# Attention block on eight cores: the scores for the row maxima in two PSUM banks at once, and one DVE reading for both

## The chip, the cores and the metric

The kernel runs on the eight cores of one Trainium2 chip, one image of the batch on each; the cores exchange nothing. The metric is the device time of the slowest core in microseconds. Each core has TensorE (PE in the profile, its weight loads PEld), VectorE (DVE), ScalarE (ACT), GpSimd (POOL) and SyncE (SP, which only issues DMAs here). Every engine takes its instructions in the order in which the program lists them; an instruction that waits for a semaphore holds up all behind it on that engine.

## The reference

An attention block with a residual, per image: `x` is 1024 tokens by 768 channels.

```python
h = gn(x)                                        # 32 groups
qkv = h @ qkv_w + qkv_b                          # 12 heads of 64
q, k = rope(q), rope(k)
attn = softmax((q * 64 ** -0.5) @ k.T)           # 1024 x 1024 per head
out = (attn @ v) @ proj_w + proj_b
return x + out
```

Softmax subtracts the maximum of each row of scores. The maximum is over all 1024 keys, one number for each query and head. It needs no great accuracy, since any number near it cancels out of the quotient.

## The kernel before

Channels lie on partitions. Products that need more than the fast float type gives are split into a high and a low part (`xn_hi`, `xn_lo`; `p_hi`, `p_lo`), and several matmuls are added up. Heads are worked in six *pairs* (0 to 5). A pair has four *units*: two heads, and for each two halves of 512 queries. A unit has eight *steps*, one for each 128 keys, so a pair has 32 steps, numbered 0 to 31.

In step i, PE does the following, in this order: two matmuls of scores for step i + 2 (`scores`, into one of three `st` banks); the *y jobs* of the step; a piece of the projections of the next pair, by a table (`X_PLAN`); row jobs; and two matmuls that multiply probabilities with V (`values`, into `u1` and `u2`). ACT takes two exponentials of each `st` bank; DVE subtracts them to get the low part (`p_low`, L804); POOL adds up the probabilities over the keys. PE's next scores wait for the low part of three steps before.

The maxima are worked one unit ahead of their use, as y jobs, in the two PSUM banks of `by`. There are three kinds. A *max* job (`mx` in the table `Y_PLAN`) is one matmul that puts 128 queries by 512 keys of scores in a bank; DVE reads it (`maximum`, L825) and writes the negative maximum to `maxes`. A unit has eight of them: four blocks of 128 queries by two halves of the keys. After the eighth DVE merges the two halves of each block (L832) to `neg_m`. A *row* job (L1107) turns `neg_m` into a row, which ACT copies into the operands of the scores (`minus_max_row`, L649); the scores of that unit wait for it. A *sum* job (L1111, L1112) adds the sums of probabilities over partitions; ACT copies its row out (`hi_sum_row`, L661).

The order of the y jobs is written out by hand in `Y_PLAN`, by step, and is the same for every pair. Job n of the whole list uses bank n modulo 2 (`y_bank`), each bank has its own semaphores `y_done` and `y_free`, and PE waits before job n for the reader of job n - 2. The first unit's eight max jobs come earlier, between the matmuls that project the queries of the second pair.

Two other things matter below. In steps 4 and 29 PE transposes V into `bx`, ACT copies its high part (L643) and DVE its low part (L818). In the last pair DVE splits the attention output in steps 1, 3, 4 and 6 (`att_low`, L856), while POOL splits the output weights (L571) between its own sums (L523, L528, L541).

Of the kernel before, what the change touches and what calls it, by code (L numbers as in the profile page):

```python
# [13 lines left out]
D = C // H  # L14
P = 128
# [4 lines left out]
Q = 512  # L20
# [96 lines left out]
for _i, _jobs in {  # L117
    0: [mx(0, 1, 0), mx(0, 1, 1)], 1: [mx(0, 1, 2), mx(0, 1, 3)], 2: [mx(0, 1, 4), mx(0, 1, 5)],
    3: [mx(0, 1, 6), mx(0, 1, 7)], 4: [row(0, 1)], 5: [mx(1, 0, 0)], 6: [("sum", -1)], 7: [mx(1, 0, 1)],
    8: [mx(1, 0, 2)], 9: [mx(1, 0, 3), mx(1, 0, 4)], 10: [mx(1, 0, 5)], 11: [mx(1, 0, 6), mx(1, 0, 7)],  # L120
    12: [row(1, 0)], 13: [("sum", 0), mx(1, 1, 0)], 14: [mx(1, 1, 1)], 15: [mx(1, 1, 2), mx(1, 1, 3)],
    17: [mx(1, 1, 4), mx(1, 1, 5)], 19: [mx(1, 1, 6), mx(1, 1, 7)], 20: [row(1, 1)], 23: [("sum", 1)],
    25: [mx(0, 0, 0, 1), mx(0, 0, 1, 1)], 26: [mx(0, 0, 2, 1), mx(0, 0, 3, 1)],
    27: [mx(0, 0, 4, 1), mx(0, 0, 5, 1)], 28: [mx(0, 0, 6, 1), mx(0, 0, 7, 1)], 29: [("sum", 2), row(0, 0, 1)],
}.items():
    Y_PLAN[_i] = _jobs
# [48 lines left out]
def build(nc, xT, wqkv, bqkv, ropeT, wp, bp, out):  # L175
# [12 lines left out]
    with ExitStack() as ctx:  # L188
# [41 lines left out]
        maxes, neg_m = sb("maxes", [P, 4, 2]), sb("neg_m", [P, 4], f32r)  # L230
# [45 lines left out]
        last_sum_bank = y_bank(("sum", LAST_UNIT))[0]  # L276
# [19 lines left out]
        y_done, y_free = [sem("y_done0"), sem("y_done1")], [sem("y_free0"), sem("y_free1")]  # L296
# [9 lines left out]
        negm_done = sem("negm_done")  # L306
# [27 lines left out]
        def _(sp):  # L334
# [31 lines left out]
            def sums_to_columns(unit):  # L366

                sp.wait_ge(lorow_done, unit + 1)
                bank, n_before = y_bank(("sum", unit))
                sp.wait_ge(y_free[bank], n_before + 1)  # L370
# [106 lines left out]
        def _(pool):  # L477
# [33 lines left out]
            def add_up(p, i):  # L511
# [18 lines left out]
                if r == 3:  # L530
                    pool.wait_ge(acc_done, unit * 3 + 3)
                    if unit:

                        bank, n_before = y_bank(("sum", unit - 1))
                        pool.wait_ge(y_done[bank], n_before + 1)
                    g.tensor_tensor(acc_sum[:], acc[:, 0], acc[:, 1], ALU.add).then_inc(fold_done, 1)
# [50 lines left out]
        def _(act):  # L587
# [40 lines left out]
            def round_qk(e, o):  # L628
                act.wait_ge(add_done[o], HALVES * (e + 1))
                if e:  # L630
# [4 lines left out]
                    act.wait_ge(negm_done, (e - 1) * UNITS + 2)  # L635
# [9 lines left out]
            def minus_max_row(job):  # L645
                _, e, h, half = job
                bank, n_before = y_bank(job)
                act.wait_ge(y_done[bank], n_before + 1)
                a.copy(qb[h][D:D + 1, half * Q:half * Q + Q], by[D:D + 1, bank]).then_inc(y_free[bank], 1)  # L649
# [6 lines left out]
            def hi_sum_row(unit):  # L656
                bank, n_before = y_bank(("sum", unit))
                act.wait_ge(y_done[bank], n_before + 1)
                rows_free(unit)
                r = SUM_ROWS[0]  # L660
                a.copy(t1(unit)[r:r + 1, :], by[r:r + 1, bank]).then_inc(y_free[bank], 1)  # L661
# [10 lines left out]
            def split_sum(unit):  # L672
                act.wait_ge(fold_done, unit + 1)
                if unit:
                    bank, n_before = y_bank(("sum", unit - 1))
                    act.wait_ge(y_done[bank], n_before + 1)
# [104 lines left out]
        def _(dve):  # L781
# [39 lines left out]
            def maximum(job):  # L821
                i = job[4]
                bank, n_before = y_bank(job)
# [88 lines left out]
            for i in range(8):  # L912
                if i == 4:
# [45 lines left out]
            bank, n_before = y_bank(("sum", LAST_UNIT))  # L959
            dve.wait_ge(y_done[bank], n_before + 1)  # L960
            for n, (part, cut) in enumerate(quarters):
                dve.wait_ge(lastlow_done, n + 1)
                v.tensor_tensor(last_low[part, :], by[part, bank, cut], last_low[part, :], ALU.add).then_inc(lastden_done, 1)
# [23 lines left out]
        def _(pe):  # L987
# [56 lines left out]
            def scores(p, i):  # L1044
                u, k = divmod(i, KT)
                h, half, n = u // HALVES, u % HALVES, p * TILES + i
                if k == 0:
# [4 lines left out]
                    bank, n_before = y_bank(("row", p, h, half))  # L1052
                    pe.wait_ge(y_free[bank], n_before + 1)
# [8 lines left out]
            def values(p, i):  # L1062
# [16 lines left out]
                if unit == LAST_UNIT:  # L1079
                    bank, n_before = y_bank(("sum", unit))  # L1080
                    if k == 0:
                        pe.wait_ge(y_free[bank], n_before)
                    m = t_.matmul(by[:, bank], ones[:], p_hi[:, k], start=k == 0, stop=k == KT - 1)
                    if k == KT - 1:
                        m.then_inc(y_done[bank], 1)

            def y_job(j):

                bank, n_before = y_bank(j)
                if n_before:  # L1090
                    pe.wait_ge(y_free[bank], n_before)
                if j[0] == "max":
# [7 lines left out]
                    qt, kh = half * 4 + i // 2, i % 2  # L1100
# [147 lines left out]
```

## Time and profile before

| | |
|---|---|
| median of three runs (lowest, highest) | 529.84 us (529.75, 531.32) |
| the profiled execution, its own time | 531.23 us |
| its span from first to last instruction, slowest core | 529.5 us |
| spans of the eight cores | 525.3 to 529.5 us |
| mean granted TensorE clock | 0.984 to 0.990 of full |

The trace is that of core 3, the slowest. The page's times are busy times; the views used below are the list of waits (who stood, and whose instruction ended the wait), groups of instructions by line and shape, and the timeline. A row of the timeline gives the start in us, the length in us, engine, line, operation, output and inputs, and how many instructions are merged in it (x2); in brackets the idle time before it and what ended it. A matmul's length is that of its whole passage; matmuls overlap, and the next one on 512 columns can start 0.23 us later.

### The profile page before, as it was taken

To read this page: it belongs to the slowest core of one execution; us is meant where nothing else is said; L and a number is where in the kernel's file an instruction comes from. 1 tells how busy PE (TensorE), PEld (TensorE's weight loads), DVE (VectorE), ACT (ScalarE), POOL (GpSimd) and SP (SyncE) were. 2 spreads that over 40 slices of the span, in tenths; PEclk is the share of its full clock that TensorE was granted. 3 is DMA by queue.
4 is the path that set the end of the run, shared out by engine and by line. 5 is a ranking of instruction groups with operands and counts; after the bars stand their busy time and mean duration, and the time that the engine had idled before them with its cause. 6 is when DMAs were issued, how large, how long until landed. Compare 5 with 4: busy or idle time off the path is not lost.

```text
span 529.5 us, 7023 instructions; the slowest of 8 cores (525.3 to 529.5 us)
## 1 busy us (share of the span) xinstructions
PE 477.8 (90%) x2086; PEld 371.6 (70%) x2086; DVE 420.1 (79%) x625; ACT 348.7 (66%) x606; POOL 360.4 (68%) x271
## 2 busy tenths in 40 slices
PE   0399999989999999999899999999999728999997
PEld 0288578666887777887778877788777416877785
DVE  5666579988788988779888898878898798575665
ACT  0442368878778687877788697777877928454630
POOL 5100039997769998698998599986989964535620
PEclk9999999999999999999999999999999958999999
DMA  8626721330622335214324235062145632200006
GB/s 208 199 59 141 177 71 30 81 81 21 151 70 71 87 74 121 79 40 121 71 61 110 71 89 121 21 150 70 42 107 172 132 127 107 72 4 1 20 12 238
DMA packets 24229, 48.72 MB, mean 92 GB/s; under 512 B 9344, under 2 KB 9344, under 8 KB 24192
## 3 DMA queue, kind: packets, MB, share of 16 engines
q1 hardware_dynamic: 24192, 48.28, 35.3%
q8 instruction: 17, 0.28, 0.2%
q14 instruction: 20, 0.16, 0.1%
HBM read 19.80 MB, written 3.19 MB: 43 GB/s over the span
## 4 chain that ended last, share of the span: by engine, by line
PE 66%; DVE 12%; issue 9%; ACT 8%; DMA 3%; POOL 1%; SPq 1%; ACTq 0%; DVEq 0%; POOLq 0%
PE bx L996 16%; PE by L1101 7%; PE bx L1014 7%; PE u L1077 6%; PE st L1058 6%; PE st L1059 6%; PE u L1071 6%; PE st L996 4%; DVE maxes L825 3%; DMA att<-xT 2%; ACT st L612 2%; DVE p_lo L804 2%; DVE raw_k L810 2%; PE by L1107 2%; PE st L1014 2%
## 5 line engine op out<-in xcount | busy, mean ns | idle before, releaser
L611 ACT ACTIVATE p_hi<-st 128x512 fp32r<-128x512 f32 x192 | 114.9, 598 | 86.7 <-PE st L1059 84.5
L804 DVE TENSOR_TENSOR p_lo<-st,p_hi 128x512 fp32r<-128x512 f32 x192 | 130.7, 683 | 22.6 <-ACT st L612 21.8
L528 POOL TENSOR_TENSOR acc<-acc,p_hi 128x512 f32<-128x512 f32 x92 | 126.5, 1396 | 27.8 <-ACT p_hi L611 23.1
L825 DVE TENSOR_REDUCE maxes<-by 128x1 f32<-128x512 f32 x192 | 124.7, 683 | 25.3 <-PE by L1101 25.2
L612 ACT ACTIVATE st<-st 128x512 f32<-128x512 f32 x192 | 114.5, 596 | 0.0
L523 POOL TENSOR_TENSOR acc<-p_hi 128x512 f32<-128x512 f32 x46 | 62.9, 1386 | 49.3 <-ACT p_hi L611 49.3
L1077 PE MATMUL u<-p_lo,vs 128*128 128x512 f32 x192 | 77.9, 406 | 5.2 <-DVE p_lo L804 3.7
L1071 PE MATMUL u<-p_hi,vs 128*128 128x512 f32 x192 | 77.7, 405 | 1.5 <-issue 1.5
L1058 PE MATMUL st<-qa,ka 128*128 128x512 f32 x192 | 76.2, 397 | 2.6 <-ACT qb L649 2.6
L1101 PE MATMUL by<-ka,qa 128*128 128x512 f32 x184 | 65.2, 408 | 13.6 <-DVE maxes L825 13.1
L1059 PE MATMUL st<-qb,kb 128*128 128x512 f32 x192 | 75.7, 394 | 0.0
L996 PE MATMUL bx<-xn_hi,w_hi 128*128 128x512 f32 x174 | 68.5, 394 | 0.2 <-DVE w_lo L793 0.2
L996 PE MATMUL bx<-xn_lo,w_hi 128*128 128x512 f32 x174 | 68.3, 392 | 0.0
L996 PE MATMUL bx<-xn_hi,w_lo 128*128 128x512 f32 x174 | 68.2, 392 | 0.0
L1101 PEld LDWEIGHTS by<-ka,qa 128*128 128x128 f32 x184 | 35.0, 190 | 28.5 <-DVE maxes L825 20.8
L1077 PEld LDWEIGHTS u<-p_lo,vs 128*128 128x128 f32 x192 | 36.7, 191 | 18.4 <-DVE p_lo L804 7.6
L541 POOL TENSOR_TENSOR sum_lo<-acc_sum,sum_hi 128x512 fp32r<-128x512 f32 x23 | 31.1, 1351 | 22.1 <-ACT sum_hi L677 21.8
L1058 PEld LDWEIGHTS st<-qa,ka 128*128 128x128 f32 x192 | 36.4, 190 | 11.8 <-issue 4.7
L1071 PEld LDWEIGHTS u<-p_hi,vs 128*128 128x128 f32 x192 | 36.6, 191 | 9.6 <-issue 3.2
L1059 PEld LDWEIGHTS st<-qb,kb 128*128 128x128 f32 x192 | 36.4, 189 | 8.0
L996 PEld LDWEIGHTS bx<-xn_hi,w_hi 128*128 128x128 f32 x174 | 32.7, 188 | 8.6 <-ACT raw_k L625 0.7
L996 PEld LDWEIGHTS bx<-xn_hi,w_lo 128*128 128x128 f32 x174 | 32.7, 188 | 7.1
(211 smaller groups left out, 802.8 us busy)
## 6 DMA issues: line engine op xcount, KB each, us to landing
w_raw<-wqkv SPq DMA_DIRECT2D x16, 384.0 KB, 3.7
ka<-k_hi SPq DMA_DIRECT2D x24, 256.0 KB, 4.3
att<-xT SPq DMA_DIRECT2D x6, 512.0 KB, 9.4
rot<-raw_q SPq DMA_DIRECT2D x48, 64.0 KB, 2.0
qa<-q_hi SPq DMA_DIRECT2D x12, 256.0 KB, 3.0
qb<-q_hi SPq DMA_DIRECT2D x12, 256.0 KB, 3.7
qa<-raw_q SPq DMA_DIRECT2D x12, 256.0 KB, 4.3
kb<-raw_k SPq DMA_DIRECT2D x12, 256.0 KB, 4.4
```

Source lines behind the costliest of these rows:

```text
L523: m = g.tensor_tensor(acc[:, j], p_hi[:, j], p_hi[:, 2 + j], ALU.add)
L528: m = g.tensor_tensor(acc[:, j], acc[:, j], p_hi[:, 2 * r + j], ALU.add)
L611: a.activation(p_hi[:, k], st[:, n % ST], ACT.Exp, scale=SCALE).then_inc(hi_done, 1)
L612: a.activation(st[:, n % ST], st[:, n % ST], ACT.Exp, scale=SCALE).then_inc(exp_done, 1)
L804: v.tensor_tensor(p_lo[:, n % (KT // 2)], st[:, n % ST], p_hi[:, i % KT], ALU.subtract).then_inc(lo_done, 1)
L825: v.tensor_reduce(maxes[:, i // 2, i % 2:i % 2 + 1], by[:, bank], AX.X, ALU.max, negate=True).then_inc(y_free[bank], 1)
L996: return t_.matmul(bank, wt[:, t * P:t * P + P], xt[:, t * N + half * Q:t * N + half * Q + Q], start=i == 0, stop=i == PROD - 1)
L1058: t_.matmul(st[:, n % ST], ka[h][:, key], qa[h][:, qs], start=True, stop=False)
L1059: t_.matmul(st[:, n % ST], kb[h][:, key], qb[h][:, qs], start=False, stop=True).then_inc(st_done, 1)
L1071: t_.matmul(u1[:], vs[h][:, k, 0:2 * D], p_hi[:, k], start=k == 0, stop=k == KT - 1)
L1077: t_.matmul(u2[:], vs[h][:, k, D:3 * D], p_lo[:, n % (KT // 2)], start=k == 0, stop=k == KT - 1).then_inc(pv_done, 1)
L1101: m = t_.matmul(by[:, bank], queries[:, qt * P:qt * P + P], keys[:, kh * Q:kh * Q + Q], start=True, stop=True)
```

## The change

A max job fills both banks now: two matmuls, 128 queries by all 1024 keys. One DVE instruction reads both banks and writes the negative maximum of the block straight to `neg_m`; the merging instruction and `maxes` are gone. A unit has four max jobs instead of eight, and `Y_PLAN` is shorter: steps 8 and 10 have none, and the third unit's first one stands in step 14 rather than 13. Sum jobs always use bank 0 and row jobs bank 1. There is one `y_done`, one `y_free` for max and row jobs, and a `sum_free` for sum jobs. Before a max job PE waits for all jobs ahead of it to be read; before a sum job for all max, row and sum jobs ahead of it; before a row job for all max and row jobs.

```diff
-    0: [mx(0, 1, 0), mx(0, 1, 1)], 1: [mx(0, 1, 2), mx(0, 1, 3)], 2: [mx(0, 1, 4), mx(0, 1, 5)],
...
+    5: [mx(1, 0, 0)], 6: [("sum", -1)], 7: [mx(1, 0, 1)], 9: [mx(1, 0, 2)], 11: [mx(1, 0, 3)], 12: [row(1, 0)],
...
+SUMS_BEFORE = {j: sum(i[0] == "sum" for i in Y_ORDER[:n]) for j, n in Y_AT.items()}
+OTHERS_BEFORE = {j: n - SUMS_BEFORE[j] for j, n in Y_AT.items()}
+def y_bank(job):
+    return {"sum": 0, "row": 1}[job[0]]
...
             def maximum(job):
                 i = job[4]
-                bank, n_before = y_bank(job)
-                dve.wait_ge(y_done[bank], n_before + 1)
-                v.tensor_reduce(maxes[:, i // 2, i % 2:i % 2 + 1], by[:, bank], AX.X, ALU.max,
-                                negate=True).then_inc(y_free[bank], 1)
-                if i == 7:
-
-                    dve.wait_ge(y_free[bank], n_before + 1)
-                    bank, n_before = y_bank((*job[:4], 6))
-                    dve.wait_ge(y_free[bank], n_before + 1)
-                    v.tensor_reduce(neg_m[:], maxes[:], AX.X, ALU.min).then_inc(negm_done, 1)
+                dve.wait_ge(y_done, Y_AT[job] + 1)
+                v.tensor_reduce(neg_m[:, i:i + 1], by[:].rearrange("p a q -> p (a q)"), AX.X, ALU.max,
+                                negate=True).then_inc(y_free, 1)
...
             def y_job(j):
 
-                bank, n_before = y_bank(j)
-                if n_before:
-                    pe.wait_ge(y_free[bank], n_before)
+                if OTHERS_BEFORE[j]:
+                    pe.wait_ge(y_free, OTHERS_BEFORE[j])
+                if j[0] != "row" and SUMS_BEFORE[j]:
+                    pe.wait_ge(sum_free, SUMS_BEFORE[j])
...
-                    qt, kh = half * 4 + i // 2, i % 2
-                    m = t_.matmul(by[:, bank], queries[:, qt * P:qt * P + P], keys[:, kh * Q:kh * Q + Q],
-                                  start=True, stop=True)
+                    qt = half * 4 + i
+                    for kh in range(HALVES):
+                        m = t_.matmul(by[:, kh], queries[:, qt * P:qt * P + P], keys[:, kh * Q:kh * Q + Q],
+                                      start=True, stop=True)
```

On PE, in steps 5 and 6 of a middle pair, before (`by<-ka,qa` is the max job of step 5, `by<-sum_hi,ones` the sum job of step 6, `u` the values, `st` the scores):

```order
L1101 MATMUL by<-ka,qa 128x512 [waits set1_k_load,set1_q_load,y_free1]
L1071 MATMUL u<-p_hi,vs 128x512 [waits hi_done]
L1077 MATMUL u<-p_lo,vs 128x512 [waits lo_done]
L1058 MATMUL st<-qa,ka 128x512 [waits y_free0,kb0_load,lo_done,set0_k_load,set0_q_load]
L1059 MATMUL st<-qb,kb 128x512
L1111 MATMUL by<-sum_hi,ones 128x512 [waits sumlo_done,y_free0]
L1112 MATMUL by<-sum_lo,ones 128x512
```

and after:

```order
L1092 MATMUL by<-ka,qa 128x512 [waits set1_q_load,set1_k_load,sum_free,y_free]
L1092 MATMUL by<-ka,qa 128x512
L1060 MATMUL u<-p_hi,vs 128x512 [waits hi_done]
L1066 MATMUL u<-p_lo,vs 128x512 [waits lo_done]
L1047 MATMUL st<-qa,ka 128x512 [waits y_free,kb0_load,lo_done,set0_k_load,set0_q_load]
L1048 MATMUL st<-qb,kb 128x512
L1101 MATMUL by<-sum_hi,ones 128x512 [waits sumlo_done,sum_free,y_free]
L1102 MATMUL by<-sum_lo,ones 128x512
```

The max job has one matmul more, and the sum job, which waited for the other bank's readers alone, waits for `y_free` of all jobs ahead of it, that max job's among them.

On PE at the end of a unit, steps 28 and 29, before (`bx<-ident,raw_v` is the transpose of V):

```order
L1101 MATMUL by<-ka,qa 128x512 [waits y_free0]
L1101 MATMUL by<-ka,qa 128x512 [waits y_free1]
L1071 MATMUL u<-p_hi,vs 128x512 [waits hi_done]
L1077 MATMUL u<-p_lo,vs 128x512 [waits lo_done]
L1058 MATMUL st<-qa,ka 128x512 [waits lo_done]
L1059 MATMUL st<-qb,kb 128x512
L1111 MATMUL by<-sum_hi,ones 128x512 [waits sumlo_done,y_free0]
```

and after:

```order
L1092 MATMUL by<-ka,qa 128x512 [waits sum_free,y_free]
L1092 MATMUL by<-ka,qa 128x512
L1060 MATMUL u<-p_hi,vs 128x512 [waits hi_done]
L1066 MATMUL u<-p_lo,vs 128x512 [waits lo_done]
L1047 MATMUL st<-qa,ka 128x512 [waits lo_done]
L1048 MATMUL st<-qb,kb 128x512
L1101 MATMUL by<-sum_hi,ones 128x512 [waits sumlo_done,sum_free,y_free]
```

Two matmuls with a bank and a wait each have become two behind one wait, and nothing else changes place.

On DVE in steps 4 to 8 of a middle pair, before (`vs<-bx,vs` is the low part of V, `p_lo` the low part of the probabilities, `w_lo` a weight split):

```order
L818 TENSOR_TENSOR vs<-bx,vs 128x8x64 [waits vhi_done]
L804 TENSOR_TENSOR p_lo<-st,p_hi 128x512 [waits pv_done,exp_done]
L825 TENSOR_REDUCE maxes<-by 128x1 [waits y_done1]
L804 TENSOR_TENSOR p_lo<-st,p_hi 128x512 [waits pv_done,exp_done]
L793 SCALAR_TENSOR_TENSOR w_lo<-w_raw,rstd,w_hi 128x768 [waits whi_done]
L804 TENSOR_TENSOR p_lo<-st,p_hi 128x512 [waits pv_done,exp_done]
L825 TENSOR_REDUCE maxes<-by 128x1 [waits y_done1]
L804 TENSOR_TENSOR p_lo<-st,p_hi 128x512 [waits pv_done,exp_done]
L837 TENSOR_TENSOR t<-u,t 64x512 [waits t1_done]
L839 TENSOR_TENSOR att<-u,t 64x512 [waits t2_done]
L825 TENSOR_REDUCE maxes<-by 128x1 [waits y_done0]
```

and after:

```order
L816 TENSOR_TENSOR vs<-bx,vs 128x8x64 [waits vhi_done]
L802 TENSOR_TENSOR p_lo<-st,p_hi 128x512 [waits pv_done,exp_done]
L822 TENSOR_REDUCE neg_m<-by 128x1 [waits y_done]
L802 TENSOR_TENSOR p_lo<-st,p_hi 128x512 [waits pv_done,exp_done]
L791 SCALAR_TENSOR_TENSOR w_lo<-w_raw,rstd,w_hi 128x768 [waits whi_done]
L802 TENSOR_TENSOR p_lo<-st,p_hi 128x512 [waits pv_done,exp_done]
L822 TENSOR_REDUCE neg_m<-by 128x1 [waits y_done]
L802 TENSOR_TENSOR p_lo<-st,p_hi 128x512 [waits pv_done,exp_done]
L828 TENSOR_TENSOR t<-u,t 64x512 [waits t1_done]
L830 TENSOR_TENSOR att<-u,t 64x512 [waits t2_done]
```

The readings of steps 5 and 7 stay in their places and read twice as much; that of step 8 is gone.

## Rows read from the trace of the kernel before

**Rows 1.** The page: busy us (share), instructions; granted clock in 40 slices, tenths.
```profile
PE 477.8 (90%) x2086; PEld 371.6 (70%) x2086; DVE 420.1 (79%) x625; ACT 348.7 (66%) x606; POOL 360.4 (68%) x271
...
PEclk9999999999999999999999999999999958999999
```

**Rows 2.** Windows, a middle stretch: length, busy us by engine, clock, DMA.
```profile
170.00:240.00 70.00, 68.49 (x308) 53.37 (x308) 59.28 (x90) 54.82 (x97) 60.44 (x44) 1.00 0.34 83
```

**Rows 3.** Waits of PE from 60 to 520 us: total, times, longest.
```profile
PE by L1101 <- DVE maxes L825: 13.1, 5, 10.9
PE u L1077 <- DVE p_lo L804: 3.7, 5, 1.5
...
PE by L1107 <- DVE neg_m L832: 0.7, 1, 0.7
```

**Rows 4.** Groups by line and shape, DVE: busy us, mean ns, idle before.
```profile
L825 DVE TENSOR_REDUCE maxes<-by 128x1 f32<-128x512 f32 x192 | 124.7, 683 | 25.3 <-PE by L1101 25.2
...
L832 DVE TENSOR_REDUCE neg_m<-maxes 128x4 fp32r<-128x8 f32 x24 | 3.9, 162 | 0.8
...
L810 DVE TENSOR_TENSOR raw_k<-raw_k,recip_b 128x512 f32<-128x512 f32 x2 | 1.4, 692 | 0.2
```

**Rows 5.** Timeline of DVE, first maxima: start, length, instruction, idle before.
```profile
55.54 1.29 DVE L825 TENSOR_REDUCE maxes<-by 128x1 f32<-128x512 f32 x2 [4.22 <-PE by L1101]
...
58.52 1.22 DVE L814 TENSOR_TENSOR raw_k<-raw_k,k_hi 128x1024 fp32r<-128x1024 f32 x1
```

**Rows 6.** Timeline of PE, first maxima.
```profile
55.01 0.73 PE L1101 MATMUL by<-k_hi,q_hi 64*128 64x512 f32 x2
...
56.79 0.73 PE L1101 MATMUL by<-k_hi,q_hi 64*128 64x512 f32 x2
```

**Rows 7.** Timeline of PE, pair 3, step 6.
```profile
287.60 0.39 PE L1059 MATMUL st<-qb,kb 128*128 128x512 f32 x1
287.82 0.39 PE L1111 MATMUL by<-sum_hi,ones 128*128 128x512 f32 x1
```

**Rows 8.** Timeline of DVE, pair 3, steps 4 and 5.
```profile
287.12 0.69 DVE L818 TENSOR_TENSOR vs<-bx,vs 128x512 fp32r<-128x512 f32 x1 [2.37 <-ACT vs L643]
...
288.33 0.68 DVE L825 TENSOR_REDUCE maxes<-by 128x1 f32<-128x512 f32 x1
```

**Rows 9.** Timeline of PE, pair 3, y jobs of steps 25 to 29.
```profile
331.90 0.62 PE L1101 MATMUL by<-ka,qa 128*128 128x512 f32 x2
...
333.73 0.62 PE L1101 MATMUL by<-ka,qa 128*128 128x512 f32 x2
...
335.79 0.62 PE L1101 MATMUL by<-ka,qa 128*128 128x512 f32 x2
...
337.16 0.91 PE L1101 MATMUL by<-ka,qa 128*128 128x512 f32 x2
...
338.83 0.43 PE L1111 MATMUL by<-sum_hi,ones 128*128 128x512 f32 x1
```

**Rows 10.** Timeline of DVE, pair 3, step 27.
```profile
336.22 1.29 DVE L825 TENSOR_REDUCE maxes<-by 128x1 f32<-128x512 f32 x2 [0.17 <-PE by L1101]
```

**Rows 11.** Timeline of PE, pair 4, step 15.
```profile
379.78 0.39 PE L1101 MATMUL by<-ka,qa 128*128 128x512 f32 x1
380.52 0.50 PE L1101 MATMUL by<-ka,qa 128*128 128x512 f32 x1 [0.36 <-DVE maxes L825]
```

**Rows 12.** Timeline of DVE, pair 4, the reading of step 14.
```profile
379.80 0.68 DVE L825 TENSOR_REDUCE maxes<-by 128x1 f32<-128x512 f32 x1
```

**Rows 13.** Timeline of PE, last pair, step 3.
```profile
433.87 1.39 PE L1101 MATMUL by<-ka,qa 128*128 128x512 f32 x2 [10.88 <-DVE maxes L825]
```

**Rows 14.** Timeline of DVE, last pair, steps 1 and 2.
```profile
422.05 10.56 DVE L856 TENSOR_TENSOR w_hi<-att,xn_hi 128x512 fp32r<-128x512 f32 x1
...
433.14 1.28 DVE L825 TENSOR_REDUCE maxes<-by 128x1 f32<-128x512 f32 x2
```

**Rows 15.** Timeline of POOL, last pair, the end of its chain.
```profile
429.58 2.48 POOL L528 TENSOR_TENSOR acc<-acc,p_hi 128x512 f32<-128x512 f32 x2
```

More of the change, by code:

```diff
@@ L368, in sums_to_columns @@
                 sp.wait_ge(lorow_done, unit + 1)
-                bank, n_before = y_bank(("sum", unit))
-                sp.wait_ge(y_free[bank], n_before + 1)
+                sp.wait_ge(sum_free, unit + 1)
                 half = unit % HALVES
@@ L532, in add_up @@
                     if unit:
-                        bank, n_before = y_bank(("sum", unit - 1))
-                        pool.wait_ge(y_done[bank], n_before + 1)
+                        pool.wait_ge(y_done, Y_AT["sum", unit - 1] + 1)
                     g.tensor_tensor(acc_sum[:], acc[:, 0], acc[:, 1], ALU.add).then_inc(fold_done, 1)
@@ L646, in minus_max_row @@
                 _, e, h, half = job
-                bank, n_before = y_bank(job)
-                act.wait_ge(y_done[bank], n_before + 1)
-                a.copy(qb[h][D:D + 1, half * Q:half * Q + Q], by[D:D + 1, bank]).then_inc(y_free[bank], 1)
+                act.wait_ge(y_done, Y_AT[job] + 1)
+                a.copy(qb[h][D:D + 1, half * Q:half * Q + Q], by[D:D + 1, y_bank(job)]).then_inc(y_free, 1)
             def rows_free(unit):
@@ L656, in hi_sum_row @@
             def hi_sum_row(unit):
-                bank, n_before = y_bank(("sum", unit))
-                act.wait_ge(y_done[bank], n_before + 1)
+                act.wait_ge(y_done, Y_AT["sum", unit] + 1)
                 rows_free(unit)
                 r = SUM_ROWS[0]
-                a.copy(t1(unit)[r:r + 1, :], by[r:r + 1, bank]).then_inc(y_free[bank], 1)
+                a.copy(t1(unit)[r:r + 1, :], by[r:r + 1, 0]).then_inc(sum_free, 1)
             def unit_out(unit):
@@ L674, in split_sum @@
                 if unit:
-                    bank, n_before = y_bank(("sum", unit - 1))
-                    act.wait_ge(y_done[bank], n_before + 1)
+                    act.wait_ge(y_done, Y_AT["sum", unit - 1] + 1)
                 a.copy(sum_hi[:], acc_sum[:]).then_inc(sumhi_done, 1)
@@ L911, in _ @@
                     qk_lo(0, o)
-            for i in range(8):
-                if i == 4:
+            for i in range(4):
+                if i == 2:
                     qk_lo(0, "k")
@@ L1050, in scores @@
                     pe.wait_ge(kb_load[h], p * 16 + 16)
-                    bank, n_before = y_bank(("row", p, h, half))
-                    pe.wait_ge(y_free[bank], n_before + 1)
+                    pe.wait_ge(y_free, OTHERS_BEFORE["row", p, h, half] + 1)
                 if n >= ST:
@@ L1110, in y_job @@
                     pe.wait_ge(sumlo_done, j[1] + 1)
-                    t_.matmul(by[:, bank], ones[:], sum_hi[:], start=True, stop=False)
-                    m = t_.matmul(by[:, bank], ones[:], sum_lo[:], start=False, stop=True)
-                m.then_inc(y_done[bank], 1)
+                    t_.matmul(by[:, y_bank(j)], ones[:], sum_hi[:], start=True, stop=False)
+                    m = t_.matmul(by[:, y_bank(j)], ones[:], sum_lo[:], start=False, stop=True)
+                m.then_inc(y_done, 1)
             pe.wait_ge(pool_setup, POOL_SETUP)
```

50 lines of the change are left out of this document (20 added, 30 removed).

## The prediction

> **What bounds the kernel now.** I read the page's busy times first: TensorE (PE) is busy for 90% of the span, VectorE (DVE) for 79%, and no other engine for more than 70% [rows 1]. The stretches of the middle say more: in 70 us of it PE is busy 68.5 us, DVE 59.3 and GpSimd 60.4, with the full clock granted [rows 2]. So from the second head pair to the fifth PE sets the pace, and DVE time counts only where PE waits for it. The list of PE's waits comes third: for the maxima 13.1 us in five waits, of which one is 10.9 us; for the low parts of the probabilities 3.7 us; for the merged maximum 0.7 us [rows 3]. Last I read the order of time around the score jobs, because there the new waits must show.
>
> A DVE instruction less is therefore worth little by itself. What matters is when PE may write a y bank again. Before, jobs alternate between two banks and each waits for the job two places earlier. After, a maximum fills both banks, and it waits until the reading of the maximum before it has ended; a row of sums waits for all earlier maxima too.
>
> **The new instruction.** Ninety-six readings of 1024 columns replace 192 of 683 ns and 24 merging ones of 162 ns [rows 4]. No reading of 1024 columns stands in the trace. From above, two readings cost 2 x 0.683 = 1.37 us. From below, 0.683 with the second half free of the fixed part: two in a row take 1.29 us [rows 5], so the second adds 0.61, and the reading can hardly be under 1.13. The nearest row is another DVE operation on 128x1024, 1.22 us [rows 5], beside 0.692 for 128x512 [rows 4]: 0.53 us for 512 more columns, which gives 0.683 + 0.53 = 1.22. I take 1.22. DVE then gains 1.29 - 1.22 = 0.07 us per reading, and per merge 0.16 less the 0.08 by which DVE's rows overlap (2 x 0.683 - 1.29): 96 x 0.07 + 24 x 0.08 = 9 us in all. It is hidden by PE, except where PE waited for DVE.
>
> **The new cycle.** From the start of a burst to the next one four things now follow each other: the second matmul starts 0.23 after the first (287.60 to 287.82 is one matmul [rows 7]); the reading starts 0.43 after the start of the matmul it waits for (335.79 to 336.22 [rows 9, 10]); it takes 1.22; PE starts again 0.05 after it (first of two readings from 433.14, so to 433.82, PE at 433.87 [rows 13, 14]). That is 0.23 + 0.43 + 1.22 + 0.05 = 1.93 us. Wherever PE comes back sooner than this, or where DVE begins late, PE now stands.
>
> *The sum row of step 6.* PE issues it at 287.82 [rows 7], while DVE begins to read the maximum of step 5 only at 288.33, since before it come a wait of 2.37 us for ScalarE's copy of V and a low part [rows 8]. Before, the sum used the other bank and didn't wait for this reading. After, PE comes to it at 287.82 + 0.23 = 288.05 (the maximum of step 5 now has two matmuls) and starts at 288.33 + 1.22 + 0.05 = 289.60: 1.55 us lost. Behind it stand the projection's matmuls and values, all of PE. Four pairs (1 to 4) show the same distance, 6.2 us; in the last pair a part falls into a wait that PE has there for output tiles, and I take 1.2.
>
> *Steps 25 to 29.* Bursts start at 331.90, 333.73, 335.79 and 337.16, the sum row at 338.83 [rows 9]. With 1.93 between them: 333.83, 335.89 (there is room), 337.82, 339.75. 339.75 - 338.83 = 0.92 us, and five such handovers are 4.6 us.
>
> *Steps 14 and 15.* DVE comes late to the reading of step 14, at 379.80 [rows 12]. PE's pair of step 15 started at 379.78, and its second matmul after a wait at 380.52 [rows 11]. Now the first starts at 379.80 + 1.22 + 0.05 = 381.07 and the second at 381.30, 0.78 later. Three pairs look so, two lose some 0.5 (their weight split on DVE is shorter): 3.4 us.
>
> *Steps 0 to 3* have about 1.83 us between bursts as 331.90 to 333.73 has; two of them fall short by 0.1: 0.2 in each of six pairs, 1.1 us. *The first pair's own maxima*, which lie between projections of the next queries: a burst at 55.01 and one at 56.79 [rows 6], the reading from 55.54 [rows 5]. Now it starts some 0.3 later, ends at 57.09, and PE goes on at 57.14 rather than 56.79. Three such steps at about 0.3, 0.9 us.
>
> *Starting again.* A wait costs PE a little more than its length: the pair at 337.16 waited and took 0.91 instead of 0.62 [rows 9], 0.29 for a wait of 0.17. I add 0.1 for each of about 20 new waits, 2 us.
>
> *What is given back.* The wait for the merged maximum (0.7) goes, and of the 3.7 us for low parts a third, since DVE has less queued [rows 3]: 2 us.
>
> *The long wait of the last pair* stays. DVE's first output split takes 10.56 us there, from 422.05, where 0.69 is usual for such an operation on 512 columns [rows 4], and it ends as GpSimd's chain without a pause does, at 429.58 + 2.48 = 432.06 [rows 14, 15]. DVE comes to it at the same place in its order, and the reading before it ends within some 0.2 us of before, so PE's 10.88 us [rows 13] stay.
>
> Sum: 6.2 + 1.2 + 4.6 + 3.4 + 1.1 + 0.9 + 2 - 2 = 17.4 us. The profiled execution took 531.23 us (529.5 of span and 1.7 around it), so 548.6; the median of the runs before is 1.4 us lower, so the forecast is **547 us**. With readings of 1.13 us some 30 waits shrink by 0.09 each, to 544; with 1.37 they grow by 0.15, to 552.
>
> The row at 287.82 shows the price of rotation: a bank in hand lets PE go on 0.5 us before DVE even begins. The Trainium skill, Perfetto Trace Analysis, section Matmuls, says that independent groups should rotate through banks so that one group's evacuation lies beside the next one's matmuls; this change gives that up, and by that rule the time goes up, as the sum has it.
>
> **Rivals.** *DVE is what counts.* The readings and merges free 9 us of DVE, and DVE is at 59.3 of 70 us [rows 2], with GpSimd as its partner. If the chain runs through DVE more than the wait list says, PE's waits for DVE other than the long one vanish: 13.1 - 10.9 + 3.7 + 0.7 = 6.6 us, so 523 us, **faster than before**. It decides if less than a third of the 17 us of bank waits appear. Against it: PE is at 98% in the middle [rows 2]. The Trainium skill, same page, section Optimizing Scalar/DVE Operations, speaks for it: an instruction on PSUM pays about 125 ns of access, and grouping helps where the engine is saturated; 96 fewer would give 12 us, an estimate from that page, and 518 us. Chance 0.05.
>
> *The waits are mostly absorbed.* After each stand of PE the other engines have caught up, so the next wait is shorter; if DVE starts its step 5 reading earlier and the handovers lose half, 8 us remain of 17: 537 us. For it: DVE's lateness at 288.33 has a wait for ScalarE in it [rows 8]. Against: that copy follows PE's own row, so it moves with PE. Chance 0.17.
>
> *The long wait falls away.* If DVE comes to its output split while GpSimd pauses, PE's 10.9 us go, and with them the two slices behind it that show a granted clock of 0.5 and 0.8 [rows 1], which I put at 1 us: 547 - 12 = 535 us. GpSimd is busy without a pause for 10 us there, so 0.07. *A second one appears*: readings now end elsewhere, and another two-input DVE instruction may meet such a GpSimd chain: 547 + 11 = 558 us, 0.09. *Nothing to measure*: losses and gains cancel within 0.3% (1.6 us, about what a measurement of this kernel can tell from no change), 530 us, 0.03.
>
> **How the numbers follow.** Forecast 0.59, absorbed 0.17, second long wait 0.09, long wait gone 0.07, DVE counts 0.05, nothing 0.03. The range from 535 to 556 holds the forecast with its bounds (544 to 552, and some 4 us for the counts of waits on each side), the absorbed case and half of the case without the long wait, and leaves out just under 0.2. Faster by over 0.3%: 0.05 and 0.01 of cases in between, 0.06; within 0.3%: 0.04; slower: 0.90.
>
> **What would show it.** The readings should take 1.22 us. PE's waits should list the sum row after DVE's reading, about 1.5 us each, in pairs 1 to 5, which is new; score bursts waiting for the reading should rise from five waits to 25 or more; PE's busy share in the middle should fall from 98% to about 94%, DVE's too. If sum rows don't wait, the largest term is wrong; if the 10.6 us instruction has gone or has a companion, the total is off by 11; if PE's share stays at 98%, the whole mechanism is.

## The result: 2.8% slower

The profiled execution of the changed kernel took 544.82 us against 531.23 before, with a span of 543.1 us against 529.5. The comparison over rounds, which leaves out executions in which one die showed a lower clock than the other (three of the five of the changed kernel), gives a ratio of 1.0278 with a 95% interval of 1.0251 to 1.0304, or 14.8 us on the 530.98 us that the kernel before took there. The forecast was 547 us. The direction and most of the size came out; three terms were wrong (the sum row of the last pair, steps 14 and 15, and the long wait of the last pair), and the last of them took most of the experiments.

Where the time went is seen best by head pair. A pair is taken from the start of its step 0, with the first scores matmul that PE issues there (for step 2), to that of the next pair, the last one to the end of the span (core 3 of both profiles; the sixth pair has index 5 and is called the last pair; the differences are taken before rounding):

| us | to pair 0 | pair 0 | 1 | 2 | 3 | 4 | last pair |
|---|---|---|---|---|---|---|---|
| before | 65.8 | 66.2 | 70.9 | 71.3 | 69.7 | 70.2 | 115.5 |
| after | 66.6 | 69.1 | 74.1 | 73.8 | 73.3 | 73.4 | 112.9 |
| difference | +0.8 | +2.8 | +3.2 | +2.5 | +3.6 | +3.2 | -2.6 |

Every pair but the last is longer by about 3 us, and the last is shorter.

The page of the profile after, its lines of busy time (us, share of the span, instructions) and of the granted clock:

```profile
PE 485.5 (89%) x2086; PEld 369.3 (68%) x2086; DVE 405.4 (75%) x505; ACT 349.5 (64%) x606; POOL 361.4 (67%) x271
...
PEclk9999999999999999999999999999999977999999
```

They answer to [rows 1]. DVE has 120 instructions and 14.7 us less, PE the same number of matmuls. DVE's saving is real, and it buys nothing. The dip of the clock in the last pair is two slices of 7 where there were a 5 and an 8.

The same middle stretch as [rows 2], in the windows view (length, then busy us of PE, PEld, DVE, ACT and POOL, granted clock, DMA):

```profile
170.00:240.00 70.00, 66.36 (x293) 50.56 (x293) 55.63 (x66) 52.21 (x92) 57.86 (x43) 1.00 0.35 85
```

PE is busy for 94.8% of it instead of 97.8%, at the full clock of 2.4 GHz in both. PE has gaps now.

The waits of PE from 60 to 520 us (total, times, longest), which answer to [rows 3]:

```profile
PE by L1101 <- DVE neg_m L822: 12.8, 10, 5.2
PE by L1092 <- DVE neg_m L822: 7.7, 13, 1.7
...
PE u L1066 <- DVE p_lo L802: 2.3, 5, 0.8
...
PE by L1097 <- DVE neg_m L822: 0.9, 2, 0.5
```

L1101 is the sum row: it never waited for a maximum before, and stands for 12.8 us now. The bursts of maxima (L1092) have many short waits where they had one long one, and the low parts of the probabilities cost 1.4 us less.

The new instruction among the costliest groups (busy us, mean ns, idle time before it), against the 683 ns of [rows 4]:

```profile
L822 DVE TENSOR_REDUCE neg_m<-by 128x1 fp32r<-128x1024 f32 x96 | 117.2, 1221 | 42.9 <-PE by L1092 42.7
```

It takes 1.22 us, as the prediction had taken it.

The sum row of step 6 in pair 3, in PE's timeline (start, length, instruction, idle before it), and DVE's at the same place; they answer to [rows 7, 8]:

```profile
297.64 0.39 PE L1048 MATMUL st<-qb,kb 128*128 128x512 f32 x1
299.43 0.50 PE L1101 MATMUL by<-sum_hi,ones 128*128 128x512 f32 x1 [1.40 <-DVE neg_m L822]
```

```profile
296.96 0.69 DVE L816 TENSOR_TENSOR vs<-bx,vs 128x512 fp32r<-128x512 f32 x1 [2.42 <-ACT vs L644]
...
298.16 1.22 DVE L822 TENSOR_REDUCE neg_m<-by 128x1 fp32r<-128x1024 f32 x1
```

The row would have started one matmul, 0.23 us, behind 297.64. It starts at 299.43, which is 0.05 us behind the reading's end at 298.16 + 1.22. That is 1.56 us late, and 1.54 to 1.56 in all four pairs.

The handover of pair 3 (steps 27 to 29) in PE's timeline, which answers to [rows 9]:

```profile
347.74 0.62 PE L1092 MATMUL by<-ka,qa 128*128 128x512 f32 x2
349.68 0.74 PE L1092 MATMUL by<-ka,qa 128*128 128x512 f32 x2 [0.39 <-DVE neg_m L822]
351.74 0.50 PE L1101 MATMUL by<-sum_hi,ones 128*128 128x512 f32 x1 [0.39 <-DVE neg_m L822]
```

The first two stand 1.94 us apart: the cycle of 1.93 us of the prediction.

The last pair. DVE's timeline there, which answers to [rows 14]:

```profile
438.92 1.30 DVE L847 TENSOR_TENSOR w_hi<-att,xn_hi 128x512 fp32r<-128x512 f32 x1
440.14 1.77 DVE L847 TENSOR_TENSOR w_lo<-att,xn_hi 128x512 fp32r<-128x512 f32 x1
...
445.60 1.58 DVE L847 TENSOR_TENSOR w_lo<-att,xn_hi 128x512 fp32r<-128x512 f32 x1
447.10 1.78 DVE L847 TENSOR_TENSOR w_lo<-att,xn_lo 128x512 fp32r<-128x512 f32 x1
...
449.41 2.82 DVE L847 TENSOR_TENSOR q_hi<-att,xn_lo 128x512 fp32r<-128x512 f32 x2
452.15 1.21 DVE L822 TENSOR_REDUCE neg_m<-by 128x1 fp32r<-128x1024 f32 x1
```

and PE's waits for it, against the one of 10.88 us in [rows 13]:

```profile
435.92 1.22 PE L1092 MATMUL by<-ka,qa 128*128 128x512 f32 x2 [1.69 <-DVE neg_m L822]
...
443.10 0.72 PE L1092 MATMUL by<-ka,qa 128*128 128x512 f32 x2 [1.69 <-DVE neg_m L822]
445.14 0.66 PE L1097 MATMUL by<-ident_r,neg_m 128*128 128x128 f32 x4 [0.39 <-DVE neg_m L822]
...
453.41 0.80 PE L1101 MATMUL by<-sum_hi,ones 128*128 128x512 f32 x1 [5.22 <-DVE neg_m L822]
```

The output split of 10.56 us has become one of 1.30, with others of 1.6 to 2.8 behind it. The sum row of step 6 then waits 5.22 us, since four output splits stand ahead of DVE's reading of step 5. PE's four waits make 9.0 us.

The whole last pair, before and then after, in the windows view (columns as above):

```profile
413.99:529.50 115.51, 96.66 (x402) 74.91 (x400) 83.19 (x117) 56.84 (x104) 56.22 (x41) 0.93 0.26 82
430.17:543.10 112.93, 97.99 (x402) 75.58 (x400) 76.22 (x102) 57.06 (x104) 56.75 (x40) 0.94 0.28 83
```

PE stands 3.9 us less there (115.51 - 96.66 = 18.85 against 14.94) and is busy 1.3 us longer with the same matmuls, which gives the 2.6 us. Before, the granted clock was near its lower level, 1.2 GHz, for the most part while PE stood anyway (0.53 from 424 to 433.8 us, without a matmul); after, it is 0.50 from 437 to 441 and from 453 to 457 us, where PE is busy for 4.0 and 3.6 us and matmuls on 512 columns start 0.43 us apart instead of 0.23.

### The profile page after: what moved, and what is told of

Read it like the earlier page. It is cut to its first block, busy times and chain, and to the rows that moved or that the text cites. A ratio compares the mean times of both kernels' runs of the same rounds, so it can differ in the third digit from the quotient of the medians.

```text
span 543.1 us, 6940 instructions; the slowest of 8 cores (538.6 to 543.1 us)
## 1 busy us (share of the span) xinstructions
PE 485.5 (89%) x2086; PEld 369.3 (68%) x2086; DVE 405.4 (75%) x505; ACT 349.5 (64%) x606; POOL 361.4 (67%) x271
## 4 chain that ended last, share of the span: by engine, by line
PE 64%; DVE 18%; issue 9%; ACT 5%; DMA 2%; SPq 0%; POOL 0%; DVEq 0%; ACTq 0%; POOLq 0%
PE bx L986 16%; PE by L1092 8%; DVE neg_m L822 7%; PE bx L1004 7%; PE u L1066 5%; PE st L1047 5%; PE st L1048 5%; PE u L1060 5%; DVE p_lo L802 4%; PE st L986 4%; DMA att<-xT 2%; PE by L1097 2%; DVE raw_k L808 2%; PE st L1004 2%; PE u L986 2%
## 5 line engine op out<-in xcount | busy, mean ns | idle before, releaser
L822 DVE TENSOR_REDUCE neg_m<-by 128x1 fp32r<-128x1024 f32 x96 | 117.2, 1221 | 42.9 <-PE by L1092 42.7
L530 POOL TENSOR_TENSOR acc<-acc,p_hi 128x512 f32<-128x512 f32 x92 | 128.5, 1418 | 20.8 <-ACT p_hi L612 15.7
L1092 PE MATMUL by<-ka,qa 128*128 128x512 f32 x184 | 62.2, 420 | 7.4 <-DVE neg_m L822 7.3
L1092 PEld LDWEIGHTS by<-ka,qa 128*128 128x128 f32 x184 | 31.4, 191 | 26.8 <-DVE neg_m L822 20.9
```

Of the source, the lines that this page charges most:

```text
L530: m = g.tensor_tensor(acc[:, j], acc[:, j], p_hi[:, 2 * r + j], ALU.add)
L822: v.tensor_reduce(neg_m[:, i:i + 1], by[:].rearrange("p a q -> p (a q)"), AX.X, ALU.max, negate=True).then_inc(y_free, 1)
L1092: m = t_.matmul(by[:, kh], queries[:, qt * P:qt * P + P], keys[:, kh * Q:kh * Q + Q], start=True, stop=True)
```

## The experiments

Theory A is that of the prediction: the loss is PE standing for the y banks, of which it has no second one in hand. Against it stood: the long reading itself makes VectorE late (B); what PE loses in one place it gets back in the next (C). For the last pair: GpSimd's chain without a pause (D) against the moment at which VectorE comes (F), or chance (G).

### The sum row out of the way (e1)

```diff
-    5: [mx(1, 0, 0)], 6: [("sum", -1)], 7: [mx(1, 0, 1)], 9: [mx(1, 0, 2)], 11: [mx(1, 0, 3)], 12: [row(1, 0)],
+    6: [("sum", -1)], 7: [mx(1, 0, 0)], 9: [mx(1, 0, 1)], 10: [mx(1, 0, 2)], 11: [mx(1, 0, 3)], 12: [row(1, 0)],
```

> The kernel after, with the four maxima of the next scores moved from steps 5, 7, 9 and 11 to steps 7, 9, 10 and 11, so that the sum row of step 6 no longer has a reading just ahead of it. Theory A (TensorE standing at the y banks makes the loss): the sum row's wait of 1.55 us and the 0.11 behind it go in pairs 1 to 4, 6.6 us, and most of the last pair's 5.4, against about 1 us of new waits between steps 9 and 11: 544.8 becomes 534 to 537. Theory B (the loss is the long reading itself, which makes VectorE late wherever it stands): TensorE waits elsewhere for the same lateness, 542 to 545.

Measured: 539.74 us, ratio to before 1.0188 (1.0162 to 1.0213): 5 us less than after, not 8 to 11. The long waits of the sum rows have gone (total, times, longest, 60 to 520 us):

```profile
PE by L1092 <- DVE neg_m L822: 10.7, 16, 3.5
PE u L1066 <- DVE p_lo L802: 3.2, 7, 1.1
PE bx L1004 <- DVE sin L855: 2.6, 1, 2.6
...
PE by L1101 <- DVE neg_m L822: 1.9, 5, 0.4
```

12.8 us at sum rows became 1.9, but bursts, low parts and an output tile took back 3.0, 0.9 and 2.2 of the 10.9. In each of pairs 1 to 4 the burst of step 7 now comes 0.45 late, in three of them that of step 15 by 0.57 to 0.71 (in one of them with the kernel after), and the last pair lost 3.5 us at a burst instead of 5.2 at a row. That pair is hardly shorter for it (111.8 us against 112.1, the middle of the eight cores). The mechanism of A holds and its price was overstated, since half of it came back: C holds here.

### One wait added to the kernel before (e2)

```diff
                 else:
+                    if j[1] % UNITS == UNITS - 1:
+                        b2, n2 = y_bank(Y_ORDER[Y_AT[j] - 1])
+                        pe.wait_ge(y_free[b2], n2 + 1)
```

> The kernel before, with one wait added on TensorE: the sum row of step 6 waits until the maximum of step 5, in the other bank, has been read. Nothing else is changed, and VectorE does the same work. Theory A: the row starts 0.05 us after a reading of 0.68 that begins 0.51 after its old place, 1.24 us later, and with the 0.11 of starting again 1.35 in each of pairs 1 to 4, 5.4 in all, with 0 to 5 more in the last pair: 536 to 541 against 531. Theory C (what TensorE loses there it gets back at later waits): under 532.5.

Measured: 535.26 us, ratio 1.0098 (1.0076 to 1.0120), or 4.0 to 6.4 us more. The view of waits has it as a new line, with no releaser named ("issue"):

```profile
PE by L1114 <- issue: 5.3, 5, 1.1
```

Pairs 1 to 4 grew by 0.7, 1.4, 1.3 and 1.3 us. VectorE's work is the same here, so the wait alone costs this, and of the expected 5.4 us 4.7 stayed.

### Two readings under the new bank rule (e3)

```diff
-                v.tensor_reduce(neg_m[:, i:i + 1], by[:].rearrange("p a q -> p (a q)"), AX.X, ALU.max,
-                                negate=True).then_inc(y_free, 1)
+                v.tensor_reduce(maxes[:, i, 0:1], by[:, 0], AX.X, ALU.max, negate=True).then_inc(half_read, 1)
+                v.tensor_reduce(maxes[:, i, 1:2], by[:, 1], AX.X, ALU.max, negate=True).then_inc(y_free, 1)
...
+                    v.tensor_reduce(neg_m[:], maxes[:], AX.X, ALU.min).then_inc(negm_done, 1)
```

> The kernel after with its bank rule (a maximum fills both banks, the next job waits until both are read), but each maximum read by two instructions of 512 columns, and merged by a third for four of them, as in the kernel before. Theory A: the two readings take 1.29 us instead of 1.22 and the row waits for the merging too, so every wait is 0.07 to 0.3 longer: 546 to 549. Theory B (the one long reading makes the loss): back to 531 to 535.

Measured: 547.89 us, ratio 1.0341 (1.0324 to 1.0358). Theory B in its first form falls: with the old instructions and the new rule for the banks the kernel is slower still. The one instruction, with the merging that it saves, is the better one, by some 3 us.

### A reading half as long (e7)

```diff
-                v.tensor_reduce(neg_m[:, i:i + 1], by[:].rearrange("p a q -> p (a q)"), AX.X, ALU.max,
+                v.tensor_reduce(neg_m[:, i:i + 1], by[:, 1], AX.X, ALU.max,
```

> The kernel after, but VectorE reads only the second of the two banks, 512 of the 1024 keys, so the first half of the keys is left out of the maximum; TensorE's work and the bank rule are as after. The reading falls from 1.22 to about 0.68 us. Theory A: every wait for a reading is 0.54 shorter, so the sum row of step 6 still waits 1.0, those of steps 28 and 29 vanish; about 2.4 us a pair, 4 in the first pair and the start, 2 in the last: 529 to 533. Theory B' (the bank rule costs the same with whatever reading, since VectorE comes late anyway): 538 to 543.

Measured: 528.95 us, ratio 0.9977 (0.9963 to 0.9991).

```profile
L822 DVE TENSOR_REDUCE neg_m<-by 128x1 fp32r<-128x512 f32 x96 | 66.1, 688 | 49.3 <-PE by L1092 49.2
```

Readings of 0.69 us instead of 1.22 take 16 us off the time, and pairs 1 to 4 are 71.4, 70.9, 70.9 and 70.9 us long, 2.2 us in all more than before; pair 0, with 63.3, is 3.0 us shorter. So the rule costs little where a reading is short enough to end before the next burst; what costs is the product of both, banks held through 1.22 us. The handover waits vanished, as expected, and the sum row still waits for 1.03 us. DVE's 51 us less gave 16.

### The sum row of step 29 behind the row (e5)

```diff
-    29: [("sum", 2), row(0, 0, 1)],
+    29: [row(0, 0, 1)], 30: [("sum", 2)],
```

> The kernel after with the sum row of the third unit moved from step 29 to step 30, behind the row of maxima. Theory A: the wait of 0.56 us of step 29 and the 0.11 behind it go in five handovers, 3.3 us in all, unless the row of step 29 takes a part of them over: 541 to 543 against 544.8. Theory C (what TensorE gains in one place it gives back at the next reading or low part, as the first experiment, which gave 5 us of the 11 expected, suggests): half of it, 543 to 544.5.

Measured: 540.72 us, ratio 1.0210 (1.0188 to 1.0233), 4 us less than after. Each of pairs 0 to 4 is shorter by 0.6 to 0.8 us, so about all of the 0.56 + 0.11 came back; step 1 of the next pair takes 0.2 us more, and step 31 gives 0.15. C does not hold at this place.

### Weights split later, in the kernel before (e4)

```diff
-WP_SPLIT = {0: (0, 1), 2: (2, 3), 8: (4, 5)}
+WP_SPLIT = {2: (0, 1), 4: (2, 3), 8: (4, 5)}
```

> The kernel before, with the projection weights of the output split two steps later in the last pair (steps 2 and 4 in place of 0 and 2), on ScalarE and GpSimd. Nothing in the y banks changes. Theory D (the 10.56 us of VectorE's first output split come from GpSimd's work without a pause): GpSimd has a pause where VectorE comes to it, the instruction takes under 2 us, TensorE's wait of 10.9 us goes and with it the fall of the clock: 519 to 523. Rival E (it is not the chain, but where VectorE itself stands, two steps into the pair): the wait stays, 530 to 532.

Measured: 524.56 us, ratio 0.9897 (0.9882 to 0.9912): this beats both kernels. The output split takes 0.84 to 0.86 us on all eight cores. But 11 us were expected and 5.6 came. Its waits of the last pair's first steps (405 to 450 us):

```profile
PE by L1101 <- DVE maxes L825: 4.7, 3, 2.1
PE bx L1014 <- DVE sin L864: 1.8, 1, 1.8
PE u L1077 <- DVE p_lo L804: 0.8, 1, 0.8
PE by L1107 <- DVE neg_m L832: 0.7, 1, 0.7
PE bx L1014 <- DVE k_hi L856: 0.6, 1, 0.6
```

The first eight output splits take 12.9 us together, against 16.5 before on the profiled core and 10.7 after: they all meet GpSimd's work, one at a time. The long wait hid these meetings: when it ended, GpSimd's chain was done and the next six splits took 0.68 or 0.69 us each. So the long wait is worth 5 us, not 11.

### VectorE comes later, in the kernel before (e6 and e9)

```diff
+                            if t == 0:
+                                v.tensor_reduce(idle[:], ident[:].unsqueeze(1).to_broadcast([P, 4, P]), AX.XY, ALU.max)
                             att_low(t)
```

> The kernel before with one more VectorE instruction (one input of 512 columns, about 0.6 us, its result unused) ahead of the first output split of the last pair, so that VectorE comes to the split 0.6 us later, about where the kernel after does; GpSimd's order is as before. Theory F (the moment at which VectorE comes decides, to within less than 1 us): the split takes 1.3 to 1.8 us instead of 10.56, TensorE's wait of 10.9 us goes, 523 to 527. Theory D (GpSimd must itself run out of released work): its work is all released here, the split still waits for the end of the chain, some 9.9 us, 530 to 532.

Measured: 530.86 us, ratio 1.0008 (0.9992 to 1.0025). The cores part: on cores 1, 3 and 4 the split takes 1.4 to 1.5 us and the span is 521.0 to 522.2; on the other five it takes 9.9 to 10.0 and the span is 526.1 to 527.3. The moment at which VectorE came seemed to tell the two apart, so e9 has 6 in place of 4 in the edit.

> The kernel before with the added VectorE instruction of the earlier experiment made half as long again (768 columns, about 0.95 us), so that VectorE comes to the first output split some 0.3 us later still. There, three of eight cores, on which VectorE came 0.35 us or more after GpSimd's low part of the sums had begun, had a split of 1.4 us, and five, on which it came after 0.26 to 0.29, one of 9.9. Theory F (the moment decides, later than about 0.3 us is in time): all eight cores have a short split, and the time falls to 522 to 525. Theory G (it is chance between cores): again a mixture, and 529 to 531.

Measured: 530.49 us, ratio 1.0001 (0.9987 to 1.0015). VectorE came later on every core, and seven of eight waited 9.6 to 9.7 us. F falls; what e6 seemed to show was not the cause.

### What tells the cores apart

Two cores of e6, first one with a short split (core 3), then one with a long one (core 5): GpSimd's last work ahead of the weights (L553), its first weight split (L572) and ScalarE's copy that releases that (L761).

```profile
416.09 2.51 POOL L553 TENSOR_TENSOR att<-att,recip_b 64x512 f32<-64x512 f32 x2
418.56 1.82 POOL L572 TENSOR_TENSOR xn_lo<-w_raw,xn_hi 128x768 fp32r<-128x768 f32 x1
...
417.57 0.84 ACT L761 CAST xn_hi<-w_raw 128x768 fp32r<-128x768 f32 x1
```

```profile
415.74 2.50 POOL L553 TENSOR_TENSOR att<-att,recip_b 64x512 f32<-64x512 f32 x2
418.21 1.82 POOL L572 TENSOR_TENSOR xn_lo<-w_raw,xn_hi 128x768 fp32r<-128x768 f32 x1
...
417.15 0.84 ACT L761 CAST xn_hi<-w_raw 128x768 fp32r<-128x768 f32 x1
```

The copy ends 0.19 us before GpSimd's work on the first (416.09 + 2.51 - 417.57 - 0.84), and 0.25 before it on the second. The same difference, taken on all eight cores of before, after, e1, e2, e3, e5, e6, e7, e9 and e12 below (in the other kernels the output splits or the weights stand in other steps), sorts them without an exception: on the 44 cores where it is 0.20 or less, or where GpSimd stood and waited for the copy, the split took 1.1 to 1.8 us; on the 36 where it is 0.22 to 0.33, it took 9.6 to 11.3. So it is GpSimd's chain (D), but what counts is its head, 2.5 to 4.3 us before VectorE comes to its split. On 40 of the 44 cores GpSimd stood there for 0.39 us or more; on the other four (three of e6, one of e9) the trace shows no gap, and that its chain is broken there too is inferred. The moment of VectorE does not sort the cores: it came 2.69 to 4.27 us after the first weight split began where its own split was short, and 2.52 to 4.19 us after it where that was long.

The Trainium skill, SBUF — State Buffer, section Who interferes with whom, says that a VectorE instruction with two inputs in SBUF contends with a GpSimd instruction that reads SBUF. The trace agrees: a split takes 1.1 to 1.8 us beside GpSimd and 0.68 without it. Of VectorE's 2-port modes that section says that whoever issues first has the shared pair for the whole instruction; here, with an instruction of two inputs, the long wait of before went on over seven GpSimd instructions.

### One wait at the head of GpSimd's chain (e12)

```diff
-                            pool.wait_ge(wphi_done, t + 1)
+                            pool.wait_ge(wphi_done, max(t + 1, 2))
```

> The kernel before with one wait changed: GpSimd's first split of the weights in the last pair waits for ScalarE's second copy (of the next block) instead of its first, so that GpSimd pauses for 0.5 us at the head of its chain; order and work are the same, and VectorE comes to its first output split some 3.5 us after that pause, as before. Theory D' (from the runs so far: on all 56 cores of seven kernels where GpSimd paused for 0.4 us or more since it summed the accumulators, the split took under 1.9 us, and where it did not pause, 44 of 48 waited for the end of the chain): the split is short on all cores, the last pair loses 4 to 6 us less, 523 to 527. Theory G (chance and the exact moment, whatever GpSimd did before): long on most cores, 529 to 532.

Measured: 526.42 us, ratio 0.9918 (0.9892 to 0.9944). Core 0, GpSimd and then VectorE:

```profile
417.16 1.84 POOL L571 TENSOR_TENSOR xn_lo<-w_raw,xn_hi 128x768 fp32r<-128x768 f32 x1 [0.54 <-ACT xn_hi L760]
```

```profile
419.86 1.50 DVE L856 TENSOR_TENSOR w_hi<-att,xn_hi 128x512 fp32r<-128x512 f32 x1
```

The split took 1.5 us on all eight cores. A pause of 0.5 to 1.0 us, with the same instructions in the same order, takes 4 us off the kernel before. With the moments above, that settles D against F and G. What happens inside GpSimd at such a break no run shows.

### Output products later, in the kernel before (e10 and e11)

```diff
-OUT_FIRST, OUT_PRODUCTS = 6, 3 * OUT_PAIRS
+OUT_FIRST, OUT_PRODUCTS = 8, 3 * OUT_PAIRS
...
-ATT_SPLIT = {1: (0,), 3: (1,), 4: (2,), 6: (3,), ATT_LATE: (LAST - 1,)}
+ATT_SPLIT = {5: (0,), 6: (1,), 7: (2,), 8: (3,), ATT_LATE: (LAST - 1,)}
```

> The kernel before with the output splits of the last pair moved from steps 1, 3, 4 and 6 to steps 5 to 8, behind GpSimd's splits of the weights, and the output products begun at step 8 instead of 6. Theory H (the last pair loses to VectorE's and GpSimd's two-input instructions meeting in its first steps, in whatever form): the splits take near 0.7 us, TensorE's waits of the last pair fall by 8 to 12 us: 519 to 523. Rival (VectorE's own work is late at those steps as well, or the tail gets longer): 525 to 530.

Measured: 530.97 us, ratio 1.0012 (1.0001 to 1.0022). A miss: the splits still met GpSimd's work, the first taking 1.3 to 4.0 us, and at step 8 PE stood where it hadn't before:

```profile
442.88 0.77 PE L1071 MATMUL u<-p_hi,vs 128*128 128x512 f32 x1 [5.05 <-issue]
```

```profile
442.10 0.67 DVE L837 TENSOR_TENSOR t<-u,t 64x512 f32<-64x512 f32 x1
```

The next unit's values need the sum of the unit before, and DVE did that only behind the late splits; "issue" names no releaser, but 442.10 + 0.67 lies 0.11 us before PE's start.

The e11 variant has output splits at 2, 4, 6 and 8, products from step 8, and the weights as in e4.

> The kernel before with the weights split at steps 2 and 4 (as in the earlier experiment, 524.6 us), and the output splits spread over steps 2, 4, 6 and 8, with the output products from step 8. Theory H: the splits still meet GpSimd's chain but are further apart, so that TensorE's waits for them fall by some 2 to 4 us against that experiment: 520 to 523. Rival (the same meetings, at other places): 524 to 526.

Measured: 531.11 us, ratio 1.0012 (0.9999 to 1.0025). Also a miss: 6.5 us slower than e4. The first split is short (1.2 to 1.6 us), but in the last pair PE stands 3.8 us at a row of maxima, where e4 has 0.7, and 3.2 us ahead of values, where e4 has 0.5.

### Three edits together, on the kernel after (e8)

It takes the edits of e1, e5 and e4.

> The kernel after with three edits: the maxima moved behind the sum row of step 6 (as in the first experiment), the sum row of step 29 moved to 30, and the projection weights split two steps later in the last pair. Theory A: 539.7 of the first experiment less 2 to 3 for step 29; in the last pair the weights change little, since VectorE's first split is already short there: 534 to 538. Rival (the last pair's loss is GpSimd's chain here too): another 4 to 6 less, 529 to 533.

Measured: 538.31 us, ratio 1.0163 (1.0143 to 1.0183). Against e1, pairs 0 to 4 are shorter by 0.6 to 0.9 us, and the last pair is longer by 1.2: the later weights don't help where GpSimd's chain is broken already. With its order mended the one instruction is still 1.6% behind the kernel before and 2.6% behind e4.

## Why the prediction came out, step by step

**The new instruction and the cycle** were right: 1.22 us, and 1.94 between bursts against 1.93.

**The sum row of step 6** was right in pairs 1 to 4 (1.54 to 1.56 against 1.55) and missed in the last pair: 5.4 us against 1.2. The prediction put it into the shadow of a wait for output tiles; instead, four output splits stood ahead of the reading it waits for. e2 shows that the wait costs most of what it says (4.7 us of 5.4); e1 shows that taking it away gives back only half, and next to nothing in the last pair.

**Steps 25 to 29** were right: two waits of 0.56 us where waits of 0.2 were, near the 0.92 per pair of the sum (0.56 + 0.56 less the 0.18 and 0.04 of before), and 1.4 in pair 0. e5 got the second of the two waits back.

**Steps 14 and 15** missed. Of 3.4 us next to nothing came: the burst of step 15 is 0.77 late in pair 1 and 0.55 in pair 0, but 0.1 in pairs 2 to 4; before, it had been about 0.5 late in pairs 1, 2 and 4. DVE's weight split ahead of the reading of step 14 in pair 4, before:

```profile
377.81 2.06 DVE L793 SCALAR_TENSOR_TENSOR w_lo<-w_raw,rstd,w_hi 128x768 fp32r<-128x768 f32 x1 [0.88 <-ACT w_hi L591]
```

and after, with that reading:

```profile
392.99 1.05 DVE L791 SCALAR_TENSOR_TENSOR w_lo<-w_raw,rstd,w_hi 128x768 fp32r<-128x768 f32 x1 [0.88 <-ACT w_hi L592]
393.96 1.21 DVE L822 TENSOR_REDUCE neg_m<-by 128x1 fp32r<-128x1024 f32 x1
```

The prediction carried over the lateness of [rows 12], which came from the split of 2.06 us. The split takes 1.05 now, so the reading begins a microsecond sooner and the cycle fits; in pair 1, where the burst is late, it takes 1.81. The duration of this DVE instruction was taken as a property of it, and it was one of the moment.

**Steps 0 to 3 and starting again** were close: 0.1 us at each of three bursts and 0.11 behind each, some 0.5 a pair where 0.2 and a share of the 2 us were put.

**Given back**: the low parts gave 1.4 us, as expected; the merged maximum's wait is gone, but rows wait 0.9 for the reading.

**The long wait stays** was the step that failed outright. The argument was that DVE comes to its split at the same place in its order. That holds, and it doesn't decide. GpSimd's timeline after, with ScalarE's copy:

```profile
431.26 2.50 POOL L553 TENSOR_TENSOR att<-att,recip_b 64x512 f32<-64x512 f32 x2
434.82 1.81 POOL L572 TENSOR_TENSOR xn_lo<-w_raw,xn_hi 128x768 fp32r<-128x768 f32 x1 [1.05 <-ACT xn_hi L758]
```

```profile
433.90 0.84 ACT L758 CAST xn_hi<-w_raw 128x768 fp32r<-128x768 f32 x1
```

PE is slower in every pair, so GpSimd is ahead of it: this work starts 1.1 us after the start of the pair's step 0 (430.2), where it started 2.3 after it before (416.31 and 414.0). GpSimd runs out of released work and waits 1.05 us for ScalarE. With that break the long wait is gone, on all eight cores. In e7, where pairs are nearly as short as before, GpSimd has no break and the split takes 11.0 to 11.3 us again. The slowdown itself removed the wait. The last pair gained just 2.6 us, where some 5 were to be had (e4, e12): PE stands 3.9 us less in it, and is busy 1.3 longer. The sum row's 5.2 us of new waiting does not explain what is missing, since in e1 the last pair is hardly shorter without it.

The rival with this wait gone gave 535 us, 12 less than the forecast. Its event happened, and its price was wrong, since it took PE's 10.88 us for the gain. The rival in which DVE counts fell with the result; in e7 the readings take 62.5 us of DVE less than readings and merging did before (66.1 against 124.7 + 3.9), and the time is 0.2% lower. The rival in which the waits are mostly absorbed (537 us) did not come true as a whole, but held for half of the sum row's wait (e1).

Of the signs named ahead, the reading, the sum rows (but for the last pair's) and PE's share came as said; of 25 bursts waiting for a reading there were 13, since many are late by only 0.1 us, which the view of waits doesn't count.

In sum: pairs 1 to 4 were put at about 3.4 us each and lost 2.5 to 3.6. The sum was 17.4 us and the profiled executions differ by 13.6. The missed steps 14 and 15 (some 3 us) and the last pair (2.6 less instead of some 1.4 more) are more than this difference; what lies between is in tenths that the sum hadn't, at steps 13 and 26, at steps 0 to 3 and in the first pair. That the total came within 4 us is in part luck: the wait of 10.88 us went against the forecast, and with the new waits beside it the last pair gained only 2.6.

## What to carry to other kernels

An instruction that does the work of two saves its own engine a little, but if it needs both buffers at once, the producer stands for the whole reading; look for what is issued right behind the consumer's late readings, and price those places. A wait that is removed need not give its full length: ask what waits next, as with e1 (half) and e4 (half); e5 gave all of it. And a very long two-input VectorE instruction beside GpSimd can be the mark of an unbroken chain, as here, where one wait at its head broke it.

## What had not been expected of the hardware

Beside GpSimd's chain a VectorE instruction with two SBUF inputs took either 1.1 to 1.8 us, about one GpSimd instruction more than by itself, or 9.6 to 11.3, to the chain's end. Between the two lie 0.02 us in the release of GpSimd's first weight split, microseconds earlier: 0.195 us ahead of the end of its work gave 1.48 us, 0.216 gave 10.52.
